# Six chained attentions: two-bank PSUM steps on even banks, and all step positions laid out anew

## The edit

Two lines in `Order` differ. A two-bank step may start on an even bank only, and a one-bank step first looks for a bank whose neighbour (b ^ 1) is not free, and takes the oldest among those. All positions in STEPS are other numbers, and the list is longer by places for engines, of which some belong to steps that the engine doesn't work in that attention. No instruction is added or taken away.

```diff
                 if wide(e):
-                    first = min((b for b in age if b + 1 in age), key=lambda b: (max(age[b], age[b + 1]), b))
+                    first = min((b for b in age if b % 2 == 0 and b + 1 in age), key=lambda b: (max(age[b], age[b + 1]), b))
                     banks = [first, first + 1]
                 else:
-                    banks = [min(age, key=age.get)]
+                    banks = [min(age, key=lambda b: (b ^ 1 in age, age[b]))]
...
     4:
-        ("nmt", 0, 4.2543, {"g": 0.8467})
-        ("nmt", 1, 9.2541, {"g": 5.8177})
-        ("nat", 0, 0.5135, {"d": 1.0439}), ("st", 0, 7.8454, {"a": 7.8801}), ("nat", 1, 1.8003, {"d": 1.6786})
+        ("nmt", 0, 4.212, {"g": -0.7248})
+        ("nmt", 1, 9.0752, {"g": 1.4609})
+        ("nat", 0, 0.7052, {"d": 1.2587}), ("st", 0, 7.2324, {"a": 7.9977}), ("nat", 1, 1.4167, {"d": 1.8091})
...
     5:
-        ("qin", 0, -4.8772), ("kin", 0, -0.6931), ("kin", 1, 1.7662), ("qin", 1, 0.8884)
-        ("nmt", 0, 4.4998, {"g": 2.9761})
-        ("nmt", 1, 9.8708, {"g": 8.4155})
+        ("qin", 0, 1.9732), ("kin", 0, 6.3196), ("kin", 1, 10.8767), ("qin", 1, 5.8409)
+        ("nmt", 0, 6.0913, {"g": -0.4965})
+        ("nmt", 1, 10.8419, {"g": 2.3064})
...
```

More of the change, by code:

```diff
@@ L80 @@
 STEPS = {
-    0: [("ldt", 0, -18.3636), ("pq", 0, -11.6913, {"q": -10.2153, "a": -10.4312}), ("pql", 0, -10.0394), ("pk", 0, -9.935,
-        {"q": -9.9244, "a": -9.3575}), ("pkl", 0, -8.8542), ("kin", 0, -6.2048), ("qin", 1, -2.64), ("qin", 0, -8.9971),
-        ("kin", 1, -5.0139), ("pen", 0, -5.1604), ("pvv", 0, -0.3446, {"q": -0.039, "d": 0.9498}), ("pvt", 0, 2.4724, {"a":
[3 rows of a table removed]
-        11.3467), ("pvg", 0, 10.2448, {"q": 10.3168}), ("nmt", 1, 7.0606, {"g": 1.2596}), ("pvout", 1, 16.2424), ("pvg", 1,
[8 rows of a table removed]
-        ("qin", 1, -3.3446), ("qin", 0, -4.037), ("kin", 1, -3.5847), ("pvv", 0, 0.0058, {"q": 1.2933, "d": 1.6339}), ("pb",
[6 rows of a table removed]
-        {"g": 41.091}), ("msk", 0, 55.3384), ("nmt", 0, 4.0877, {"g": 1.6509}), ("pvout", 0, 12.3445), ("pvg", 0, 10.9699,
-        {"q": 11.0148}), ("nmt", 1, 8.1832, {"g": 5.124}), ("pvout", 1, 15.841), ("pvg", 1, 14.9584, {"q": 15.145}), ("nat",
[5 rows of a table removed]
-        ("hlo", 1, 28.6258), ("hlo", 2, 32.126), ("hlo", 3, 32.2961)],
@@ L111 @@
[L111 to L117, removed]
[6 rows of a table removed]
@@ L124 @@
[L124 to L128, removed]
[3 rows of a table removed]
-        37.2859}), ("lnB", 2, 54.086, {"g": 49.4688}), ("nmt", 0, 2.6187, {"g": 0.1191}), ("pvout", 0, 13.2768), ("pvg", 0,
[8 rows of a table removed]
-        ("qin", 0, -2.2976), ("qin", 1, 0.8111), ("kin", 1, -2.1809), ("pvv", 0, 1.6542, {"q": 1.7267, "a": 2.7504}),
-        ("otr", 0, 16.5081, {"d": 16.9647}), ("otr", 1, 17.6615, {"d": 17.5221}), ("ott", 0, 19.0738, {"a": 19.6471}),
-        ("opr", 0, 20.3225, {"q": 20.3515, "d": 21.6753}), ("lnA", 0, 34.2254, {"g": 32.9537}), ("lnB", 0, 53.8714, {"g":
-        96.4748}), ("nmt", 0, 4.2543, {"g": 0.8467}), ("pvout", 0, 12.4732), ("pvg", 0, 11.4026, {"q": 11.6895}), ("nmt", 1,
[6 rows of a table removed]
@@ L151 @@
-    5: [("ldn", 0, -21.179), ("clnA", 0, -16.4979, {"g": -19.4247}), ("clnB", 0, -14.9926), ("ctr", 0, -13.5275, {"a":
-        -12.423}), ("xtr", 0, -11.9209, {"a": -11.6815}), ("pq", 0, -11.2196, {"q": -10.4022, "a": -9.3816}), ("pql", 0,
-        -8.2996), ("pk", 0, -9.6626, {"q": -9.6271, "a": -9.3774}), ("pkl", 0, -8.2301), ("qin", 0, -4.8772), ("kin", 0,
-        -0.6931), ("kin", 1, 1.7662), ("qin", 1, 0.8884), ("pvv", 0, 1.1115, {"q": 1.1497, "a": 2.5721}), ("otr", 0, 15.415,
[12 rows of a table removed]
-        ("hlo", 1, 25.4298), ("hlo", 2, 27.0878), ("hlo", 3, 28.1551)],
+        0: [("ldt", 0, -18.1219), ("pq", 0, -11.3638, {"q": -10.9228, "a": -10.0337, "d": -57.6491}), ("pql", 0,
@@ new lines @@
+        -9.757), ("pk", 0, -10.3767, {"q": -9.9784, "a": -9.43, "d": -7.196}), ("pkl", 0, -8.1393), ("kin", 0,
+        -5.0224), ("qin", 1, -2.5144), ("qin", 0, -3.4506), ("kin", 1, -3.6328), ("pen", 0, -7.2815), ("pvv", 0,
[4 rows of a table added]
+        0.5569}), ("pvout", 0, 10.5516), ("pvg", 0, 10.3471, {"q": 10.3862}), ("nmt", 1, 6.693, {"g": 2.3016}),
[8 rows of a table added]
+        23.5986}), ("pkl", 0, -9.0514), ("kin", 0, -10.0565), ("qin", 1, -6.9814), ("qin", 0, -7.3203), ("kin", 1,
[15 rows of a table added]
+        29.2875), ("hlo", 2, 31.5938), ("hlo", 3, 32.3926)],
@@ new lines @@
+        2: [("xtr", 0, -13.6024, {"a": -13.1917}), ("xtl", 0, -13.1599), ("pq", 0, -12.7728, {"q": -12.6463, "a":
+        -12.1301, "d": 36.4875}), ("pql", 0, -11.1707), ("q0b", 0, -9.0799), ("pk", 0, -10.5576, {"q": -9.7585, "a":
+        -9.749, "d": -93.8555}), ("pkl", 0, -9.296), ("qin", 0, -7.3851), ("pen", 0, -7.3981), ("e0", 0, -7.6425),
+        ("len", 0, -6.6927), ("kin", 0, -8.3956), ("qin", 1, -5.2958), ("kin", 1, -2.1482), ("pen", 1, -3.2918),
+        ("pvv", 0, 1.9733, {"q": 2.3035, "a": 1.925, "d": -62.9849}), ("otr", 0, 16.2743, {"d": 16.3331}), ("res", 0,
@@ new lines @@
+        12.7374), ("otr", 1, 16.3303, {"d": 16.4304}), ("lnA", 0, 21.6115, {"g": 21.0592}), ("lnB", 0, 28.0682, {"a":
+        30.4793, "g": 25.1473}), ("msk", 0, 59.0929), ("nmt", 0, 5.2135, {"g": 0.2671}), ("pvout", 0, 12.7272),
+        ("pvg", 0, 10.5589, {"q": 12.5368}), ("nmt", 1, 7.602, {"g": 3.4687}), ("pvout", 1, 15.5833), ("pvg", 1,
[6 rows of a table added]
+        3: [("ldn", 0, -24.2086), ("xtr", 0, -14.5723, {"a": -14.4287}), ("cmk", 0, -13.6731), ("ctr", 0, -12.6272,
+        {"a": -11.5241}), ("pq", 0, -13.0288, {"q": -12.7796, "a": -11.5562, "d": -31.8981}), ("pql", 0, -11.03),
@@ new lines @@
+        ("pk", 0, -10.1048, {"q": -10.0998, "a": -9.4454, "d": -27.4281}), ("pkl", 0, -8.5174), ("q0b", 0, -9.1962),
+        ("e0", 0, -6.909), ("len", 0, -6.3833), ("pen", 0, -6.8832), ("qin", 0, -5.6502), ("kin", 0, -6.1961), ("pen",
+        1, -4.5331), ("qin", 1, -4.7244), ("kin", 1, -5.3532), ("pvv", 0, 1.6342, {"q": 1.8729, "a": 1.6836, "d":
+        71.8771}), ("otr", 0, 13.8554, {"d": 14.5405}), ("res", 0, 11.0903), ("otr", 1, 16.966, {"d": 17.3519}),
[4 rows of a table added]
+        -0.3081}), ("pvout", 0, 13.1477), ("pvg", 0, 12.8601, {"q": 12.9449}), ("nmt", 1, 8.0379, {"g": 2.7325}),
[8 rows of a table added]
@@ new lines @@
+        ("pkl", 0, -8.2071), ("kin", 0, -5.717), ("qin", 0, -0.8236), ("qin", 1, 2.743), ("kin", 1, 1.7157), ("pvv",
[10 rows of a table added]
+        5: [("ldn", 0, -16.5438), ("clnA", 0, -17.2548, {"g": -24.3831}), ("clnB", 0, -14.1336), ("ctr", 0, -14.185,
+        {"a": -13.1319}), ("xtr", 0, -11.0438, {"a": -10.7187}), ("pq", 0, -10.0766, {"q": -9.563, "a": -9.8854, "d":
+        -10.8905}), ("pql", 0, -8.7188), ("pk", 0, -10.1493, {"q": -8.7547, "a": -9.5906, "d": 15.8749}), ("pkl", 0,
+        -7.7228), ("qin", 0, 1.9732), ("kin", 0, 6.3196), ("kin", 1, 10.8767), ("qin", 1, 5.8409), ("pvv", 0, 1.3401,
[7 rows of a table added]
@@ L168 @@
+        -0.4965}), ("pvout", 0, 13.0305), ("pvg", 0, 12.0408, {"q": 12.6117}), ("nmt", 1, 10.8419, {"g": 2.3064}),
[6 rows of a table added]
+        26.3016), ("hlo", 2, 28.5492), ("hlo", 3, 29.563)],
 }
```

## What the kernel has to compute

```python
def attend(q_in, kv, ...):                     # six times, with other weights, masks and norms
    q, k, v = q_in @ Wq.T, kv @ Wk.T, kv @ Wv.T            # 16 heads of 16
    s = einsum('bhqd,bhkd->bhqk', q, k)                    # 256 x 256 for each head
    s = where(mask, s, -inf)                               # padding, causal or length masks in three of them
    return softmax(s / 4) @ v
# 0: x = norm(x + attend(x, ctx) @ Wo)                     padding mask and a given mask
# 1: x = ln(x + attend(x, ctx) @ Wo); x = ln(x + tanh(x @ W1 + b1) @ W2 + b2)      1024 wide inside
# 2: x = ln(x + attend(x, x))                              causal
# 3: x = ln(x + attend(x, ctx)); x = ln(x + relu(x @ F1 + b) @ F2 + b); x = ln(x)
# 4: x = ln(x + attend(x, x) @ Wo)
# 5: x = x + attend(x, ln(ctx)) @ Wo; x = x + relu(ln(x) @ W1 + b1) @ W2 + b2      1024 wide inside
```

## Where the time went without the edit

| | before |
|---|---|
| median of 3 runs, us | 2460.05 (2456.91 to 2465.18) |
| span of the profiled execution, us | 2468.1 |
| TensorE busy, us (share) | 2353.1 (95%) |
| VectorE busy, us (share) | 1891.6 (77%) |
| ScalarE busy, us (share) | 1453.6 (59%) |
| GpSimd busy, us (share) | 1100.0 (45%) |
| mean granted TensorE clock | 0.989 of full speed |

### Profiler output for the unedited kernel

How to read it: one execution, slowest core, us unless ns; L and a number is a source line. 1 busy time by engine, 2 the same in 40 slices (tenths; PEclk the granted TensorE clock), 3 DMA queues, 4 the chain that set the end, 5 groups by cost and what they waited for, 6 DMA issues and landing times.

```text
span 2468.1 us, 74288 instructions
## 1 busy us (share of the span) xinstructions
PE 2353.1 (95%) x29536; PEld 1830.1 (74%) x29536; DVE 1891.6 (77%) x4532; ACT 1453.6 (59%) x2321; POOL 1100.0 (45%) x1606
## 2 busy tenths in 40 slices
PE   6999999999999999999999999998999999999997
PEld 5777776788888778788766666666666678888876
DVE  6999998767777766777788888876788776666662
ACT  2545455555555554555566777665666677666664
POOL 1333433434444443554456787864234443333220
PEclk8999999999999999999999999999999999999999
DMA  7544433211111111322233222223222221111120
GB/s 204 135 123 116 108 91 95 91 64 67 64 63 61 45 56 49 116 89 89 87 104 101 93 82 91 73 77 127 90 86 86 94 72 60 60 63 64 60 84 14
DMA packets 138423, 209.26 MB, mean 85 GB/s; under 512 B 43857, under 2 KB 52321, under 8 KB 138082
## 3 DMA queue, kind: packets, MB, share of 16 engines
q1 hardware_dynamic: 113506, 201.03, 24.9%
q0 software_dynamic: 24576, 3.49, 1.1%
HBM read 40.70 MB, written 4.19 MB: 18 GB/s over the span
## 4 chain that ended last, share of the span: by engine, by line
PE 82%; DVE 9%; DMA 3%; issue 3%; ACT 2%; POOL 2%; SPq 0%; DVEq 0%; ACTq 0%
PE ps L685 20%; PE ps L688 14%; PE ps L928 12%; PE ps L757 9%; PE ps L1027 8%; PE ps L739 7%; PE ps L675 4%; DVE mx L1384 3%; PE ps L747 2%; DMA q_st<-shifts_t 2%; PE ps L678 2%; PE ps L762 2%; POOL q_st L1511 1%; PE ps L857 1%; ACT pt L1112 1%
## 5 line engine op out<-in xcount | busy, mean ns | idle before, releaser
L1112 ACT ACTIVATE pt<-ps 128x1024 f32<-128x1024 f32 (+1 forms) x768 | 751.6, 990 | 353.1 <-PE ps L757 235.8
L1511 POOL DMA_DIRECT2D q_st<-shifts_t x768 | 457.0, 600 | 825.8 <-DVE shifts_t L1396 824.8
L1384 DVE TENSOR_REDUCE mx<-ps 128x4 f32<-128x1024 f32 x560 | 675.6, 1217 | 182.8 <-PE ps L739 170.9
L757 PE MATMUL ps<-q_st,k_st 64*128 64x256 f32 (+1 forms) x3072 | 360.7, 316 | 32.2 <-DMA q_st<-shifts_t 20.8
L928 PE MATMUL ps<-pt,vaug 128*32 128x256 f32 (+1 forms) x6144 | 366.3, 377 | 3.6 <-ACT vT L1101 1.3
L739 PE MATMUL ps<-k_st,q_st 64*128 64x256 f32 (+1 forms) x3072 | 333.5, 300 | 17.4 <-ACT pt L1112 4.5
L757 PEld LDWEIGHTS ps<-q_st,k_st 64*128 64x128 f32 x3072 | 234.0, 187 | 134.8 <-issue 68.4
L739 PEld LDWEIGHTS ps<-k_st,q_st 64*128 64x128 f32 x3072 | 235.9, 188 | 71.0 <-issue 40.4
L928 PEld LDWEIGHTS ps<-pt,vaug 128*32 128x32 f32 x6144 | 182.6, 110 | 123.7 <-issue 17.2
L1162 ACT ACTIVATE hT<-ps,cols 128x256 f32<-128x256 f32 x288 | 121.1, 474 | 181.2 <-PE ps L688 126.3
L1027 PE MATMUL ps<-down_hi,hT_r 64*128 64x256 f32 x2048 | 210.4, 284 | 7.0 <-DVE hT_r L1300 6.6
(11 more groups left out here) (154 smaller groups left out, 4799.6 us busy)
## 6 DMA issues: line engine op xcount, KB each, us to landing
q_st<-qk SPq DMA_DIRECT2D x576, 128.0 KB
k_st<-qk SPq DMA_DIRECT2D x576, 128.0 KB, 2.1
q_st<-shifts_t POOLq DMA_DIRECT2D x768, 4.0 KB, 1.9
weights<-in_weights SPq DMA_DIRECT2D x19, 512.0 KB, 4.6
cT<-in_ctx_t SPq DMA_DIRECT2D x32, 256.0 KB, 2.9
cn<-in_ctx SPq DMA_DIRECT2D x32, 256.0 KB, 2.8
xT<-in_x_t SPq DMA_DIRECT2D x16, 256.0 KB, 3.1
xn<-in_x SPq DMA_DIRECT2D x16, 256.0 KB, 3.4
```

The source lines that it names most:

```text
L757: return nc.tensor.matmul(scores_of(e)[:, j, kh, 0:S - q0], lhs, rhs, start=kh == first, stop=last)
L1112: nc.scalar.activation(pt[:, g % PT_SLOTS, :, 0:used], scores_of(e).rearrange("p j a b -> p j (a b)")[:, :, 0:used], ACT.Exp, scale=SCALE) ...
L1384: last = nc.vector.reduce_max(out, found, AX)
L1511: nc.gpsimd.dma_start(rows[:, b], shifts_t[32 * b:32 * b + 32, i, :]).then_inc(split_in[rot][i], 16)
```

## A guess before measuring

The prediction took TensorE to bound the kernel, busy for 2260.04 of 2338 us in the steady stretch. Its terms summed as 2460 - 12 - 6 - 2 = 2440 us, with a range of 2408 to 2472 us.

## Measured

New time over old: 1.0327, so slower.

The changed kernel takes 2542.61 us (median, 2535.27 to 2547.37) against 2461.62 us of the kernel before in the same rounds: a ratio of 1.0327, 95% interval 1.0301 to 1.0352. It is slower by 3.3%, about 81 us.

A forecast was written before the change was run, and what follows sets the result against it.

The forecast's parts named there:

- the change can move idle time only: TensorE, whole kernel: its 2353 us of work stay; at most 78 us of idle lie in the steady stretch.
- Its sum, 2460 less 12, 6 and 2 us of waits saved: Whole kernel: shifts save 12 us, bank waits 6 us, scattered waits and gaps 2 us, giving 2440 us.
- GpSimd sends the shifts earlier: Score steps waiting 20.8 us for q_st shifts: earlier GpSimd places in every attention return some 12 us.
- Even pairs and the new order: PSUM bank waits on ScalarE's exponential or VectorE's maximum, 11.6 us: fewer broken pairs and spread steps save 6 us.
- The way to a slower end: Score steps take recently read even pairs; bank waits triple, shifts gain nothing: about 2483 us; slower by over 0.3%: 0.20.

## Review

### Why the prediction was wrong

**The main cause.** The new list puts loads of q and k that are needed soon behind loads that have to wait. SyncE takes its queue in order, so a load whose own buffer is free stands still while the load ahead of it waits for a score step of another element. In attention 4 this is the first k load of the next element ahead of the second q load of the present one; in attention 5 each k load stands behind a q load that waits longer. TensorE's score steps then wait 57.7 us for q, 6.7 us for k, and 22.5 us without a named releaser, where the kernel before shows no wait for such a load and 0.4 us without a releaser. Exchanging the two neighbours in attention 4, with one number, took the changed kernel from 2542.6 to 2459.6 us; two more numbers, each moving a k load of attention 5 ahead of the q load it stood behind, took it to 2430.3 us, 1.4% under the kernel before (ratio 0.9862, interval 0.9842 to 0.9882). With all three, 10.7 us of waits for q, none for k and 2.1 us without a releaser are left. The Trainium skill says, on the page "DMA: Bandwidth & Descriptors", section "Anatomy of one DMA — SWDGE (gpsimd) path", that a wait for a semaphore takes place on the sequencer that issues the DMA, before it is sent out. That section is about transfers that GpSimd issues; for SyncE's the trace agrees: SyncE sent the k load 0.04 us after the score step's end and the q load behind it 1.92 us later still, though the scores that this one waits for were an element older.

**The slower clock nearly doubled the price.** It was forecast that the change can move idle time only, as no matmul is added. But busy time moved as well. With the two loads of attention 4 back in the old order, the profiled span falls by 85.0 us (2545.5 to 2460.5), of which 47.8 us are idle time and 37.2 us busy time of the same 29536 matmuls. The mean clock accounts for the latter, by an estimate from these two profiles: busy time times granted clock is the same in both, 2342.5 x 0.974 and 2305.3 x 0.990, some 2282 us. Between 1600 and 1960 us the mean granted clock was 0.90 of full speed, a mixture of 2.4 GHz and 1.2 GHz, where TensorE stood idle for q 16 times, for 2.0 to 3.8 us, about once in an element; with the two loads in the other order it was 0.98, and with all three numbers 1.00. Around one such wait, of 3.78 us until 1660.57 us, the windows of the changed kernel read (stretch, its length, TensorE's busy time and matmuls, granted clock, DMA share, GB/s):

```profile
1652.00:1656.00 4.00, 4.00 (x60) 1.00 0.11 37
1656.00:1660.00 4.00, 0.79 (x12) 0.99 0.52 176
1660.00:1664.00 4.00, 3.43 (x10) 0.50 0.28 103
1664.00:1668.00 4.00, 4.00 (x39) 0.66 0.00 0
1668.00:1672.00 4.00, 3.97 (x72) 1.00 0.27 99
```

After the idle stretch TensorE is busy again, but its granted clock is 0.50, which is 1.2 GHz; from 1668 us on it is 1.00 again, or 2.4 GHz. Not every such wait has this price: in the kernel before with attention 4's new load places alone, most of the waits for q there were of 0.4 to 1.6 us, and the mean clock of that stretch was 0.98.

**What the forecast looked at and what it left out.** Two of its steps failed. Its sum, 2460 less 12, 6 and 2 us of waits saved, put the moved places of the q and k loads at nothing, without a reason; the waits at these steps measure 86.9 us (57.7 + 6.7 + 22.5), against 12.8 us with the three numbers changed. And its premise that all the change can move is idle time left out the slower matmuls behind such waits, 37.2 us in the exchange of attention 4 alone. It took the rows of the kernel before, and asked which of its waits the new list shortens. It asked only once, for the bank rule, which new waits the list makes. The places of the q and k loads lay in the whole diff: the second q load of attention 4 moved from 0.81 to 2.74, past the next element's first k load, and the first k load of attention 5 from -0.69 to 6.32, past the second q load. No row of the kernel before could show their cost, since nothing waited for these loads there; the order in the queue, and what each load waits for, could.

**Step by step.**

- GpSimd sends the shifts earlier, and some 12 us of that wait come back: the wait did fall, but not all of it by GpSimd's places. It went from 20.8 to 3.8 us, and stands at 6.9 us with the three numbers changed, where TensorE no longer stood still for the loads. But it was already down to 12.0 us with the bank rule alone, and to 12.8 us with attention 4's load places alone, and in both GpSimd's places are the old ones. Against these, some 5 to 6 us are left for GpSimd; no run moved its places by themselves.
- Even pairs and the new order save 6 us of waits for banks that are still being read: wrong. Summed over the rows, the waits for VectorE's maximum and ScalarE's exponential rose from 19.0 to 28.6 us, and to 28.2 us with the three numbers changed. With the bank rule alone they are 15.6 us, so the rise came with the new places.
- The way to a slower end, with bank waits tripled to some 2483 us, had the right direction by the wrong mechanism. The bank rule alone gave 2474.75 us (ratio 1.0054, 1.0033 to 1.0076), and bank waits were lower there (15.6 us). What its 14 us are made of stays open.
- The sum of 2440 us is what the change gives without the loads: 2440.97 us with all eight places of the loads put back. That the two numbers meet is luck, as the gain comes about otherwise than forecast. In that run's profile TensorE's busy time is 58.6 us less than before (2294.5 against 2353.1) and its idle time 28.7 us more (143.7 against 115.0). So no idle time was saved on balance. The same matmuls, at nearly the same mean clock (0.991 against 0.989), cover less time in the new order; why was not tried.

### What to carry to other kernels

Where an engine issues its transfers in order, read a new schedule queue by queue: for every transfer, what the ones ahead of it wait for, and whether that comes later than what it needs itself. A new order can make waits that the old profile has no row for, so the rows of before bound what it can save and not what it can cost. And where TensorE is the bottleneck, look at the granted clock behind a recurring idle stretch of some microseconds: where it falls, the stretch costs more than its length.

### What the runs showed of the hardware beside this

The price of the idle stretches was not expected: 37.2 us of slower matmuls beside 47.8 us of waiting, from waits of mostly 2.0 to 3.8 us.

VectorE's busy time rose from 1891.6 to 1957.2 us with the same 4532 instructions, and stayed there (1958.4 us) when the loads were put back, so it belongs to the rest of the change. The two steps that form the shifts from the maximum grew most, from 69.3 to 103.4 us together, and why is open; other groups shrank. Two more groups that grew are these, of the kernel before and then of the changed one (line, operation, count, busy us, mean ns, idle before; hT_r is a part of a feed-forward's hidden layer, hbuf the normalised x):

```profile
L1300 DVE TENSOR_TENSOR hT_r<-hT,hT_r 128x512 fp32r<-128x512 f32 x128 | 87.0, 689 | 46.4 <-ACT hT_r L1162 42.7
...
L1194 DVE TENSOR_SCALAR hbuf<-xn,mv,rstd 128x256 f32<-128x256 f32 x32 | 11.7, 409 | 2.3 <-POOL rstd L1497 2.3
```

```profile
L1309 DVE TENSOR_TENSOR hT_r<-hT,hT_r 128x512 fp32r<-128x512 f32 x128 | 107.5, 840 | 51.1 <-ACT hT_r L1171 50.3
...
L1203 DVE TENSOR_SCALAR hbuf<-xn,mv,rstd 128x256 f32<-128x256 f32 x32 | 33.0, 1070 | 0.0
```

The hbuf operation, from SBUF to SBUF, took 409 ns and now takes 1070 ns on the mean. The timeline of the changed kernel shows what runs beside it:

```profile
2122.35 0.66 DVE L1309 TENSOR_TENSOR hT_r<-hT,hT_r 128x512 fp32r<-128x512 f32 x1
...
2123.88 1.27 POOL L1536 TENSOR_TENSOR xn<-xn,tiles 128x512 f32<-128x512 f32 x1
2124.45 1.25 DVE L1309 TENSOR_TENSOR hT_r<-hT,hT_r 128x512 fp32r<-128x512 f32 x1 [0.31 <-ACT hT_r L1171]
2125.11 1.74 POOL L1566 TENSOR_TENSOR xn<-xn,tiles 128x512 f32<-128x512 f32 x1
2125.62 2.75 DVE L1203 TENSOR_SCALAR hbuf<-xn,mv,rstd 128x256 f32<-128x256 f32 x2
```

Started while GpSimd is idle, the hT_r step takes 0.66 us; started while GpSimd works on xn, it takes 1.25 us, and ends 0.55 us after that step of GpSimd. The Trainium skill, page "SBUF — State Buffer", section "SBUF: two separate sides", says that VectorE, in some kinds of operation, and GpSimd share a pair of SBUF ports which the one that starts first keeps for the whole instruction. The trace agrees with it in these rows, and no run set out to test it. TensorE's waits for hT_r are 6.6 us before and 19.5 or 19.6 us in every version measured here with the new places; how much of that the slower VectorE steps make is not shown.
